# Moving the transposes of the attention result one slot later, taking the low parts of x ahead of row maxima, and a gate product by a scalar operand

**Profiler page.** One profiled execution on the slowest core, in us unless ns is written; L12 is line 12 of the kernel. 1 busy time (PEld: TensorE's weight loads), 2 busy tenths in 40 slices (PEclk: granted clock), 3 DMA queues, 4 the chain that ended last, 5 costly groups with the idle time before them and its releaser, 6 DMA issues. The chain is left out here.

```text
span 448.5 us, 11289 instructions
## 1 busy us (share of the span) xinstructions
PE 390.8 (87%) x3638; PEld 347.0 (77%) x3638; DVE 314.6 (70%) x812; ACT 169.8 (38%) x409; POOL 202.8 (45%) x376
## 2 busy tenths in 40 slices
PE   5362979999999999999999999999999999998980
PEld 4352878989787979798888989798979787887850
DVE  5568537778778778787878788788777767552354
ACT  5341344434343434343434434343434343433200
POOL 6235143433646364636464554636464633340414
PEclk9658898999999999999999999999999999978586
DMA  5397873929394958677685939393949396010000
GB/s 143 74 196 127 124 109 92 155 72 168 86 145 99 142 94 149 97 139 106 129 115 123 120 108 140 90 160 86 152 105 148 88 145 119 5 32 1 12 0 24
DMA packets 145828, 47.30 MB, mean 105 GB/s; under 512 B 104349, under 2 KB 142113, under 8 KB 145802
## 3 DMA queue, kind: packets, MB, share of 16 engines
q1 hardware_dynamic: 139898, 42.65, 59.7%
q10 hardware_dynamic: 5184, 2.36, 2.8%
q0 software_dynamic: 720, 1.97, 1.4%
HBM read 30.70 MB, written 14.68 MB: 101 GB/s over the span
## 5 line engine op out<-in xcount | busy, mean ns | idle before, releaser
L996 PE MATMUL ps_pv<-v_diag,probs 128*128 128x18 f32 (+1 forms) x1280 | 186.8, 256 | 2.3 <-ACT pv_main L548 2.3
L996 PEld LDWEIGHTS ps_pv<-v_diag,probs 128*128 128x128 f32 x1280 | 179.4, 197 | 6.2 <-issue 2.2
L590 ACT ACTIVATE probs<-ps_ab 128x512 f32<-128x512 f32 x160 | 95.4, 596 | 156.4 <-PE ps_ab L955 156.4
L766 DVE TENSOR_REDUCE row_max<-ps_ab 128x2 f32<-128x512 f32 (+3 forms) x176 | 110.2, 637 | 43.8 <-PE ps_ab L972 42.1
L955 PE MATMUL ps_ab<-q_plain,k_diag 128*128 128x128 bf16 (+2 forms) x640 | 114.8, 222 | 0.0
L972 PE MATMUL ps_ab<-k_plain,q_diag 128*128 128x192 bf16 (+3 forms) x512 | 97.7, 240 | 0.0
L955 PEld LDWEIGHTS ps_ab<-q_plain,k_diag 128*128 128x128 bf16 x640 | 80.0, 137 | 5.9 <-issue 0.6
L945 PE MATMUL ps_ab<-mask_a_bf,ident_bf 128*128 128x128 bf16 (+2 forms) x176 | 44.5, 253 | 12.4 <-DMA q_diag<-plain_parts 12.1
L972 PEld LDWEIGHTS ps_ab<-k_plain,q_diag 128*128 128x128 bf16 x512 | 52.4, 110 | 2.9
L471 POOL COPY v_diag<-v_rows 64x128 f32<-64x128 f32 x64 | 19.1, 299 | 72.1 <-ACT v_rows L612 70.1
L752 DVE TENSOR_REDUCE y_sel<-ps_m 128x128 f32<-128x1024 f32 x30 | 36.5, 1216 | 6.2 <-PE ps_m L923 6.2
(11 more groups left out here) (161 smaller groups left out, 720.0 us busy)
## 6 DMA issues: line engine op xcount, KB each, us to landing
plain_parts<-rot SPq DMA_DIRECT2D x180, 64.0 KB, 2.0
k_plain<-plain_parts SPq DMA_DIRECT2D x16, 384.0 KB, 3.8
q_diag<-plain_parts SPq DMA_DIRECT2D x32, 192.0 KB, 5.5
q_plain<-plain_parts SPq DMA_DIRECT2D x16, 384.0 KB, 6.3
k_diag<-plain_parts SPq DMA_DIRECT2D x32, 192.0 KB, 6.5
x_in<-in_L_attn_x_dram SPq DMA_DIRECT2D x16, 128.0 KB, 5.9
x_res<-in_L_attn_x_dram SPq DMA_DIRECT2D x16, 128.0 KB, 3.2
out_dram<-y_out POOLq DMA_DIRECT2D x15, 128.0 KB, 2.5
```

What stands on the lines that cost most here:

```text
L590: act.activation(probs[:, k % PR, :], ps_b[k % 2], ACT.Exp, scale=SCALE)\
L766: last = dve.tensor_reduce(row_max[:, NBLK - 1 - j, groups[0]:groups[-1] + 1], scores[:, :, col:col + width(j)], AX.X, ALU.max)
L996: mm = pe.matmul(to, probs[:, k % PR, 128 * i:128 * i + 128], moving, start=(k % (NCH // 2) == 0 and i == 0), stop=True, skip_group_check= ...
```

**Starting point.**

| quantity | value |
|---|---|
| median time (3 runs) | 452.26 us (452.15 to 452.28) |
| the profiled execution's own time, and its span | 450.19 us, 448.5 us |
| PE busy in matmuls | 390.8 us, 87% |
| DVE busy | 314.6 us, 70% |
| POOL busy | 202.8 us, 45% |
| ACT busy | 169.8 us, 38% |
| gate product (L864, 128x2, 15 times) | 13.9 us, mean 926 ns |
| x1t_lo (L806), xt_lo (L810) | means 425 ns, 414 ns |
| y_sel reduction (L752, 30 times) | mean 1216 ns |

**Computes.**

```python
x = L0_attn_x                                     # [16, 256, 128] f32
q, k, v = x @ wq + bq, x @ wk + bk, x @ wv + bv   # split into 16 heads of 8
q, k = rope(q), rope(k)
attn = softmax(q k^T / sqrt(8) + causal)
x = layernorm(x + (attn v) @ wo + bo)
logits = x @ wg                                   # 8 experts, argmax
gate = softmax(logits)[argmax] * (place in expert's queue < capacity)
out = gate * (x @ W[argmax]^T + b[argmax])
x = layernorm(x + out)
```

**Patch.** Five things are rewritten. (1) PE transposes `attn` at the end of slot 4 in place of slot 3, and ACT copies the transposes in slot 5 in place of slot 3, ahead of that slot's exponential. (2) DVE makes `xt_lo` and `x1t_lo` at the beginning of slot 8, ahead of the two row maxima there, in this order; before, `x1t_lo` stood after the maximum of slot 7 and `xt_lo` after the maxima of slot 8. (3) The gate product is two operations on one column with a scalar operand from SBUF, in place of one product of two 128x2 tiles. (4) The access patterns of the value products are written out with a stream length `STREAM`, which equals the old 18 columns, so the products have the addresses and lengths that they had. (5) ACT's copies of the value products have their patterns written as groups by columns.

```diff
+STREAM = GC
+SCRATCH = 16 * STREAM
+VALUES = 4 * PAIRS * GC
...
-                act.activation(pv_main[:, :, cols], ps_acc[:, 0:2, :, :].rearrange("p a g c -> p a (g c)"), ACT.Copy)\
+                act.activation(pv_main[:, :, cols].rearrange("p a (g c) -> p a g c", g=HALF), ps_acc[:, 0:2, :, :], ACT.Copy)\
...
-                    if slot == 3 and has(d):
+                    if slot == 5 and has(d):
                         after(act, "at_ready", d, 1, 1)
                         after(act, "y_ready", d)
                         act.activation(attn_t[:, :], ps_n[:, 0:S], ACT.Copy).then_inc(s_["at_done"], 1)
...
                 for slot in range(SLOTS):
+                    if slot == 8 and has(n):
+                        after(dve, "xh_done", n, 1, 1)
+                        dve.tensor_tensor(xt_lo[p][:, :], ps_m[:, 1, 0:S], xt_hi[p][:, :].bitcast(f32), ALU.subtract)\
+                            .then_inc(s_["xl_done"], 1)
+                    if slot == 8 and has(d):
+                        after(dve, "x1h_done", d, 1, 1)
+                        dve.tensor_tensor(x1t_lo[:, :], ps_n[:, 0:S], x1t_hi[:, :].bitcast(f32), ALU.subtract)\
+                            .then_inc(s_["x1l_done"], 1)
                     for t, k in maxima_at(slot, a, b):
...
-                    if slot == 7 and has(d):
-                        after(dve, "x1h_done", d, 1, 1)
-                        dve.tensor_tensor(x1t_lo[:, :], ps_n[:, 0:S], x1t_hi[:, :].bitcast(f32), ALU.subtract)\
-                            .then_inc(s_["x1l_done"], 1)
-                    if slot == 8 and has(n):
-                        after(dve, "xh_done", n, 1, 1)
-                        dve.tensor_tensor(xt_lo[p][:, :], ps_m[:, 1, 0:S], xt_hi[p][:, :].bitcast(f32), ALU.subtract)\
-                            .then_inc(s_["xl_done"], 1)
...
-                        dve.tensor_tensor(gate_of(d)[:, :], n_kept[:, :], gate[:, :], ALU.mult).then_inc(s_["gk_done"], 1)
+                        for t in range(2):
+                            last = dve.tensor_scalar(gate_of(d)[:, t:t + 1], n_kept[:, t:t + 1], gate[:, t:t + 1], None, ALU.mult)
+                        last.then_inc(s_["gk_done"], 1)
...
-                    if slot == 3 and has(d):
+                    if slot == 4 and has(d):
                         after(pe, "normed", d, 1, 1)
                         after(pe, "maxrows_done", b)
                         for t in range(2):
                             mm = pe.transpose(ps_n[:, 128 * t:128 * t + 128], attn[:, t, :], C("ident"))
```

More of the change, by code:

```diff
@@ L178, in layer_kernel @@
         max_rows = sb("max_rows", [2 * MAX_ROWS, S], bf)
-        v_diag = [sb(f"v_diag{p}", [128, NBLK, PAIRS, PH, VC]) for p in range(2)]
+        v_diag = [sb(f"v_diag{p}", [128, VALUES + STREAM - GC]) for p in range(2)]
         k_diag = [sb(f"k_diag{p}", [128, PAIRS, NBLK, PH, BLK], bf) for p in range(2)]
@@ L205, in layer_kernel @@
         ps_pv = pb("ps_pv", [128, 512])
-        ps_acc = ps_pv[:, 0:4 * HALF * GC].rearrange("p (a g c) -> p a g c", a=4, g=HALF)
+        ps_acc = ps_pv[:, 0:SCRATCH].rearrange("p (a g c) -> p a g c", a=4, g=HALF)[:, :, :, 0:GC]
         ps_m = pb("ps_m", [128, 2, 512])
@@ L279, in by_half, with v_rows_of @@
             return t[:, :, :].rearrange("p j (half m) -> p j half m", half=2)
+        def v_rows_of(p):
+            return v_diag[p][:, 0:VALUES].rearrange("p (j g h c) -> p j g h c", j=NBLK, g=PAIRS, h=PH)
         def expert_bank(d, t):
@@ L468, in step @@
                         for hl in range(PH):
-                            dst = v_diag[p][BLK * hl:BLK * hl + BLK, jj:NBLK:2, :, hl, 0:HD]
+                            dst = v_rows_of(p)[BLK * hl:BLK * hl + BLK, jj:NBLK:2, :, hl, 0:HD]
                             src = v_rows[BLK * jj:BLK * jj + BLK, :, :].rearrange("p t (g c) -> p t g c", g=PAIRS)
@@ L512, in step @@
                     after(pool, "rot3_done", n, 1, 1)
-                    pool.memset(v_diag[1][:, :, :, :, :].rearrange("p j g h c -> p (j g h c)"), 0.0).then_inc(s_["start_pool"], 1)
+                    pool.memset(v_diag[1][:, :], 0.0).then_inc(s_["start_pool"], 1)
                 if has(e):
@@ L545, in copy_half @@
                     at = 64 - 64 * t
-                    act.activation(pv_rest[64:128, t, cols], ps_acc[at:at + 64, 2 + t, :, :].rearrange("p g c -> p (g c)"),
-                                   ACT.Copy)
-                act.activation(pv_main[:, :, cols], ps_acc[:, 0:2, :, :].rearrange("p a g c -> p a (g c)"), ACT.Copy)\
+                    act.activation(pv_rest[64:128, t, cols].rearrange("p (g c) -> p g c", g=HALF), ps_acc[at:at + 64, 2 + t, :, :], ACT.Copy)
+                act.activation(pv_main[:, :, cols].rearrange("p a (g c) -> p a g c", g=HALF), ps_acc[:, 0:2, :, :], ACT.Copy)\
                     .then_inc(s_["pv_copied"], 1)
@@ L600, in step @@
                         narrow_tables()
-                        act.activation(v_diag[0][:, :, :, :, :].rearrange("p j g h c -> p (j g h c)"),
-                                       zero[:, :].broadcast_to([128, NBLK * PAIRS * GC]), ACT.Copy).then_inc(s_["start_act"], 1)
+                        act.activation(v_diag[0][:, :], zero[:, :].broadcast_to([128, VALUES + STREAM - GC]), ACT.Copy).then_inc(s_["start_act"], 1)
                     if slot == 8 and is_step(s, -1):
@@ L723, in start_last @@
                 for p in range(2):
-                    last = dve.tensor_copy(v_diag[p][:, :, :, :, HD].rearrange("p j g h -> p (j g) h"),
+                    last = dve.tensor_copy(v_rows_of(p)[:, :, :, :, HD].rearrange("p j g h -> p (j g) h"),
                                            C("head_is").unsqueeze(1).broadcast_to([128, NBLK * PAIRS, PH]))
@@ L987, in value_tile @@
                 kind, h = B_CHUNKS[k]
-                v = v_diag[q][:, :, :, :, :].rearrange("p j g h c -> p j g (h c)")
                 if kind in ("first", "last_first"):
[L990 to L993, removed]
-                else:
-                    to, moving = ps_acc[:, 1, i, :], v[:, 1 if kind == "second" else 2, HALF * h + i, :]
+                    gi, region, j = (0 if kind == "first" else 2) + i // 2, i % 2, 0
+                else:
+                    gi, region, j = i, 1, {"rest": 1, "second": 1, "third": 2}[kind]
+                at, v_at = STREAM * (HALF * region + gi), GC * (PAIRS * j + HALF * h + gi)
+                if kind == "rest":
+                    at, apart, v_apart, segments = STREAM * (HALF * 2 + gi), STREAM * HALF, 2 * PAIRS * GC, 2
+                else:
+                    apart, v_apart, segments = GC, GC, 1
+                to = bass.AP(tensor=ps_pv, offset=at, ap=[[512, 128], [apart, segments], [1, STREAM]])
+                moving = bass.AP(tensor=v_diag[q], offset=v_at, ap=[[VALUES + STREAM - GC, 128], [v_apart, segments], [1, STREAM]])
                 mm = pe.matmul(to, probs[:, k % PR, 128 * i:128 * i + 128], moving,
```

**Predicted.** The prediction took PE to bound the middle of the run, stopping for DVE in each step. Its terms, 2.1 plus 2.8 plus 2 less 1.4, gave about 5.5 us less: 446.8 us, between 441.5 and 452.

**After the run.** The kernel now needs 3.3% more time.

The changed kernel takes 468.96 us (median of 4 executions, 466.14 to 474.88), the kernel before 452.27 us beside it: a ratio of 1.0327, with a 95% interval of 1.0244 to 1.0409. It is slower.

What follows compares the result with a forecast made beforehand.

Steps and rivals of the forecast that it cites:

- The wait of 0.75 us for attn: PE's stops at the transposes of attn, 10.5 us in 14 waits, were to go with the transposes a slot later.
- Most of it comes back at the transposes of x1: Within each step, PE was to arrive 0.8 us earlier and wait at the x1 transposes instead, DVE's chain being no earlier.
- Small gaps of 0.15 us a step: Gaps in which DVE waited for PE were to go, some 0.15 us a step, 2.1 us over 14 steps.
- The wait for xt_lo goes: With xt_lo ahead of the maxima, PE was to save 2.8 us outside the start and perhaps 2 of 3.1 us there.
- x1t_lo behind xt_lo may cost 0.1 us a step: x1t_lo was to end near 246.5 us, just when the logits begin, perhaps costing 0.1 us a step, 1.4 us in all.
- The gate product gets 0.6 us shorter: The gate product, 0.93 us, was to shorten by some 0.6 us where DVE later waits for PE anyway, gaining nothing.
- The sum: Gains of 2.1, 2.8 and 2 us, less 1.4 us, were to make the kernel about 5.5 us faster.
- The way to a slower kernel that was named: x1t_lo delays logits and maxima 0.5 us a step and the attn wait returns whole: 455 us; slower by over 0.2%: 0.12.

**Why the prediction was wrong.**

The main cause of the slowdown is TensorE's granted clock. Moving the transposes of attn a slot later lengthened PE's stop in each step from 0.77 to 1.17 us (means in the middle of the run), and with it the clock fell to half (1.2 GHz) in the middle, for 27 us at a time. In the profile one such fall made two steps 12.7 us longer than their counterparts of before, of 17.9 us in all; the rest lies mostly at the start and near the end, where the kernel before has half clock too.

Four runs bear it out. With the transposes put back alone, the stop was 0.74 us, no such fall was in the trace, and the time was that of before (ratio 1.0032, interval 0.9973 to 1.0091). With the transposes moved alone, the stop was as long as in the changed kernel, and 4 of 11 executions took 466 to 485 us, at mean clocks of 0.877 to 0.914 against 0.928 to 0.944 in the other seven. With part of the changed kernel's stop filled by products that nothing reads, the stop was 0.67 us, the one trace has full clock in the middle up to 368 us, and the time was 454 to 465 us, where the kernel before took 449 to 465 us on the same chip. And the kernel before, with only attn delayed so that its stop grew to 1.11 us, took 463 to 502 us, against 450 to 460 us beside it; its longer step accounts for 5 us of that.

Point by point:

- *The wait of 0.75 us for attn goes.* Right: the transposes no longer wait in the steps of the middle.
- *Most of it comes back at the transposes of x1, since DVE's chain is no earlier.* This step failed. The wait came back, but earlier and longer: at the mask of the chunk in slot 4, whose bank waits for the row maximum that DVE takes behind attn: 15.4 us against 10.5 us before. The trace of before showed that maximum directly behind attn on DVE, and the program showed who needs it; the prediction looked only at the end of DVE's chain. With DVE's normalisation moved behind that maximum, the wait did turn up at x1, 13.1 us in 14 stops: the chain was read rightly, the first waiter on it was not.
- *Small gaps of 0.15 us a step go.* No: the step of 23.73 us became 23.80 us.
- *The wait for xt_lo goes: 2.8 us outside the start and 2 us of the 3.1 us there.* This term of 4.8 us was too large. All waits for xt_lo together fell by 2.5 us, from 5.9 to 3.4 us. Of the 2.8 us, 2.0 were two stops in the first 60 us, and only five of 0.15 us lay in the middle; those went. Of the 3.1 us, 2.9 stayed. With the early low parts, the gate and the rewritten copies but without the moved transposes, a step took 23.64 us, 0.09 us less than before.
- *x1t_lo behind xt_lo may cost 0.1 us a step.* No wait for it in the middle; only the one of 0.9 us near the end, which before has too.
- *The gate product gets 0.6 us shorter, to no effect.* One operation of 926 ns in the mean became two of 210 ns, 0.5 us less, and the kernel without the moved transposes was no faster. The 926 ns are a mean of two cases: twelve times the product took 1.05 to 1.14 us, as when it ran from 204.88 to 206.01 us while POOL's product of 128x512 ran from 204.69 to 205.99 us, and three times, near the end, 0.16 us.
- *The sum.* This is the step that decided the outcome. It gave 5.5 us less by adding up waits as if every product kept its duration; it had no term for the clock, and one fall alone cost 12.7 us. The way to a slower kernel that was named, logits held up by x1t_lo, was the wrong one.

The Trainium skill, on the page "TensorE: Matmul & The Clock Gate", section "What's actually happening", says that a gate sets the array's clock by how busy PE has recently been. On the same page of the Trainium skill, the section "A second HAM failure mode: psum-queue depth-cycling" tells of a kernel of 512-column bf16 products in which short idle times between groups of products come often enough to make the clock swing. The profiles here agree in that short stops went with falls: with a stop of 1.17 us every 23.8 us the clock fell in the middle, with one of 0.77 us it held.

What stays open: why 9 of 10 executions of the changed kernel took over 465 us but only 4 of 11 of the one with the transposes alone, when their stops are alike (the eleven ran on another chip than six of the ten); why one stop of some 1.17 us is followed by a fall and others like it are not; and what the clock did in the slowest executions of the kernel before (463.6 to 464.9 us, mean clock 0.913 to 0.916), of which no trace was kept.

**What to carry to other kernels.**

When a wait is moved rather than removed, follow the releasing engine's order beyond the awaited result: the next thing it makes may have a reader that now arrives first. Ask of every stop of TensorE not only how long it is but what the clock does behind it; here a stop 0.4 us longer made a step only 0.07 us longer in itself, and cost 12.7 us through one fall of the clock. And where such falls occur, look at the spread of many executions beside the median, and at the granted clock by stretches, before explaining a difference by waits.

**What was unexpected of the hardware.**

Half clock came shortly after a stop, in the profile of the changed kernel 1.2 us after PE resumed; in the other falls of the middle it came 1.0 to 2.4 us after stops of 0.93 to 1.31 us. It then held for 27 us, although PE was busy in matmuls for all of that time (27.20 us of the 27.20 us from 336.7 to 363.9 us; the ends of products are modelled in the profile). It ended in the expert products, of 512 columns each. The timeline of PE in the changed kernel:

```profile
361.21 0.78 PE L917 MATMUL ps_m<-we_hi,x1t_hi 128*128 128x512 f32 x1
...
363.50 0.62 PE L918 MATMUL ps_m<-we_lo,x1t_hi 128*128 128x512 f32 x1
363.92 0.42 PE L919 MATMUL ps_m<-we_hi,x1t_lo 128*128 128x512 f32 x1
364.18 0.39 PE L930 MATMUL ps_m<-route_rows,route 128*128 128x512 f32 x1
```

The products of 512 columns take 0.62 us and more up to 363.50 us and 0.39 us from 364.18 us on. In the other two falls of 27 us, in the second profile of the changed kernel and in that of the moved transposes, the clock came back in the same products. The shorter falls, of 17 us and of 3.5 us, ended at the end of the projections of 256 columns; in the one shown here those projections ran from 351.98 us on, at half clock, and did not end it.
